# Score products of three batch pairs: two products of 32 columns in place of one of 64

### What does this kernel compute?

```python
q = _l2norm(q)
k = _l2norm(k)
kb = k * beta[..., None]
# (batch, head, chunk, 32, 32)
A = jnp.where(tri, 0.0, -jnp.einsum('bhncd,bhnmd->bhncm', kb, k))
# A is inverted as (I - A), then, chunk after chunk:
def step(S, inp):
    qi, ki, ui, wi = inp
    attn = jnp.where(tri_s, 0.0, qi @ jnp.swapaxes(ki, -1, -2))
    u_i = ui - wi @ S
    o = qi @ S + attn @ u_i
    S = S + jnp.swapaxes(ki, -1, -2) @ u_i
    return (S, o)
```

### What does the change do?

Each block's product with 64 columns (32 of the keys, 32 of the queries) becomes two products with 32 columns, first the keys' for all four heads, then the queries' for all four. The columns of PSUM that they write are the same, the operands too, and the half is still signalled by its last instruction. It holds for pairs 1, 2 and 3; pair 0 is made by `scores_first`, which isn't touched.

```diff
                 bank = bank_of(QB, "masked", u * 2 + half + 1)
-                ins = chunks(range(8 * half, 8 * half + 8), lambda m: bank, 64, lambda q, m: kq_t[q, 0, m, :],
-                             lambda q, m: kq_t[q, 0:2 + u % 2:1 + u % 2, m, :])
+                for m in range(8 * half, 8 * half + 8):
+                    for k in (0, 1 + u % 2):
+                        ins = heads(bank, 64 * m % 512 + C * (k > 0), C, lambda q: kq_t[q, 0, m, :], lambda q: kq_t[q, k, m, :],
+                                    start=True, stop=True)
                 ins.then_inc(s["g_done"], 1)
```

### Where does the old version spend its time?

The page is one execution under the profiler, slowest core; times in us unless marked ns, Lnnn a source line. Parts: engine busy times, 40 slices in busy tenths (PEclk is TensorE's granted clock), DMA queues, the critical chain, the costliest instruction groups (busy, mean ns, idle before and its releaser), DMA issues.

```text
span 383.5 us, 14706 instructions
## 1 busy us (share of the span) xinstructions
PE 324.1 (85%) x6387; PEld 243.8 (64%) x6387; DVE 251.8 (66%) x590; ACT 150.9 (39%) x271; POOL 141.5 (37%) x236
## 2 busy tenths in 40 slices
PE   8897987779797778887588998989987579779996
PEld 8443555666644665455467785777865458667886
DVE  2969866632377966959948484496878664622756
ACT  1432724102146123540135655634676245632221
POOL 3768105017304131896232726117306544005200
PEclk9998999675989559955559999978999699969999
DMA  7611020141420125121315042231211332101100
GB/s 240 201 29 17 11 35 5 58 72 42 90 56 4 58 67 109 38 39 39 107 58 127 3 71 72 72 97 46 79 28 36 103 97 63 56 27 48 29 27 27
DMA packets 59325, 23.83 MB, mean 62 GB/s; under 512 B 36864, under 2 KB 57088, under 8 KB 59136
## 3 DMA queue, kind: packets, MB, share of 16 engines
q1 hardware_dynamic: 51744, 14.26, 15.9%
q10 hardware_dynamic: 5984, 5.51, 4.5%
q0 software_dynamic: 1536, 3.15, 2.8%
HBM read 13.40 MB, written 9.50 MB: 60 GB/s over the span
## 4 chain that ended last, share of the span: by engine, by line
PE 63%; DVE 15%; issue 8%; DMA 6%; ACT 4%; POOL 2%; SPq 1%; DVEq 0%; ACTq 0%; POOLq 0%
PE psum L558 21%; PE psum L742 8%; PE psum L679 6%; PE psum L611 4%; PE psum L768 4%; PE psum L704 3%; PE psum L895 2%; PE psum L753 2%; DMA x_sb<-in_x 2%; PE psum L598 2%; DMA t<-t_d 2%; PE psum L797 2%; PE psum L805 2%; DMA t_d<-t_it 2%; PE psum L729 1%
## 5 line engine op out<-in xcount | busy, mean ns | idle before, releaser
L437 POOL TENSOR_TENSOR rn<-ss,mh 128x16 f32<-128x16 f32 x8 | 24.9, 3129 | 43.1 <-DVE ss L1253 41.6
L497 POOL DMA_INDIRECT back<-yg_d,slots x24 | 23.1, 963 | 41.0 <-issue 41.0
L485 POOL DMA_INDIRECT xg_d<-cen,slots x24 | 24.4, 1019 | 34.4 <-DVE slots L1434 26.4
L558 PE MATMUL psum<-v_hc,toep_room 32*32 32x64 f32 x768 | 26.3, 282 | 6.7 <-issue 6.7
L768 PE MATMUL psum<-w_sb,v_room 128*128 x180 | 27.2, 297 | 4.0 <-ACT v_room L1033 3.5
L768 PEld LDWEIGHTS psum<-w_sb,v_room 128*128 128x128 f32 x180 | 24.6, 206 | 6.4 <-issue 5.6
L1470 DVE TENSOR_TENSOR v_room<-toep_room,psum 128x512 f32<-128x512 f32 (+1 forms) x24 | 15.6, 650 | 19.1 <-ACT toep_room L1026 19.1
L558 PEld LDWEIGHTS psum<-v_hc,toep_room 32*32 32x32 f32 x768 | 21.3, 128 | 9.5 <-issue 9.5
L475 POOL TENSOR_TENSOR g<-gm,mh 128x16 f32<-128x16 f32 x4 | 11.7, 2927 | 40.1 <-DVE gm L1589 40.1
L558 PE MATMUL psum<-vb,t_t 32*32 32x32 f32 x512 | 15.1, 213 | 9.9 <-issue 6.9
L558 PEld LDWEIGHTS psum<-vb,t_t 32*32 32x32 f32 x512 | 12.1, 122 | 16.5 <-issue 16.1
(11 more groups left out here) (268 smaller groups left out, 891.0 us busy)
## 6 DMA issues: line engine op xcount, KB each, us to landing
xg<-xg_d SPq DMA_DIRECT2D x12, 256.0 KB, 3.0
v_room<-in_w ACTq DMA_DIRECT2D x8, 256.0 KB, 2.9
xg_d<-back ACTq DMA_DIRECT2D x8, 256.0 KB, 2.2
toep_room<-in_toep SPq DMA_DIRECT2D x1, 1536.0 KB, 12.3
yg_d<-wvc SPq DMA_DIRECT2D x6, 256.0 KB, 2.3
a_d<-a_hc SPq DMA_DIRECT2D x4, 256.0 KB, 3.2
t<-t_d SPq DMA_DIRECT2D x4, 256.0 KB, 3.5
w_sb<-in_w ACTq DMA_DIRECT2D x4, 256.0 KB, 2.9
```

Of the source, the lines that this page charges most:

```text
L437: pool.tensor_tensor(rn[:, a, :], ss[:, a, :], mh[:, 0:M], ALU.pow).then_inc(s["rn_ready"], 1)
L485: pool.indirect_dma_start(xg_d[b % 2][:, :], to, cen2[:, j, :], None).then_inc(s["scattered"], 16)
L497: pool.indirect_dma_start(back[:, k, j, :], None, yg_d[c % 2][:, :], of).then_inc(s["gathered"], 16)
L558: ins = pe.matmul(bank[q, col:col + n], lhs(q), rhs(q), skip_group_check=True, **kw)
```

### How long did it take before?

| | |
|---|---|
| median of 3 runs | 387.61 us (385.5 to 391.06) |
| profiled execution, its own time | 385.5 us |
| its span | 383.5 us |
| PE (matmul) busy | 324.1 us, 85%, 6387 instructions |
| PEld (weight load) busy | 243.8 us, 64%, 6387 instructions |
| DVE busy | 251.8 us, 66% |
| ACT busy | 150.9 us, 39% |
| POOL busy | 141.5 us, 37% |
| chain that ended last: PE, DVE, issue | 63%, 15%, 8% |
| DMA queue of kind "instruction" | 51 packets, 0.84 MB |

### Did it help?

Change in run time: +2.9%.

| | before | after |
|---|---|---|
| median, 6 runs each | 386.56 us (384.31 to 391.06) | 397.01 us (395.34 to 397.86) |
| ratio, 95% interval | | 1.029 (1.025 to 1.034) |
| span of the profiled execution | 383.5 us | 395.4 us |
| PE busy, matmuls | 324.1 us, 6387 | 331.4 us, 6771 |
| DVE, ACT, POOL busy | 251.8, 150.9, 141.5 us | 251.6, 151.0, 141.3 us |

What follows compares the result with a forecast made beforehand. The prediction took TensorE's stream of small products, limited by instruction supply, as the bound: 1.5 us execution + 3 + 1 + 2.5 us for pairs 1, 2 and 3 = 8, less about 1, so 7 us; 394.5 us, range 389 to 401.

Steps and rivals of the forecast that it cites:

- The supply of instructions bounds the dense stretches: At TensorE's small products under the scans, 31 to 32 ns each, the number of products counts more than their columns.
- Pair 1, 3 us for the supply: Its scores lie in the stretch with the stops, all on the path: 128 more products cost 3 us.
- Pair 2, "which leaves time to catch up: 1 us": Its scores lie between scan steps that wait for other engines by turns, so 128 more products cost only 1 us.
- Pair 3's first half ahead of the longest "stop": Before the 3.79 us stop at 188 us, 64 more products cost 2 us; with the partly hidden second half, 2.5 us.
- The products as such, 1.5 us for six halves: Executing the split score halves costs 0.1 to 0.5 us a half, 1.5 us for six, apart from instruction supply.
- One us swallowed by later waits: Later waits on other engines absorb about 1 us of the 8 us sum.
- The way to no slowdown: Stops only change places, split halves fill time already lost, ending near 388 us; chance of within 2% was 0.55.

### Why was the prediction right in direction and range, and wrong in some of its steps?

The main cause of the 10.5 us: TensorE gets its instructions in blocks of 256 (128 matmuls with their weight loads), one about every 4 us in the dense stretches (those of 32x32 products under the scans; a pair's stretch is the time between the same two pieces of work around its scores), and the change adds three blocks' worth, five sixths of it where the kernel already used instructions about as fast as they came. Adding 64 products that write nothing of use (128 matmuls, 128 weight loads) at pair 2's scores made that stretch as long with 2 columns (26.92 us) as with 32 (26.89 us), against 22.4 to 24.4 us in four kernels without them. The same instructions added behind large matmuls ran in 1.28 us without a stop, and that kernel took 0.998 of the time before (0.991 to 1.004). The clock was 1.00 there and 0.52 to 0.56 at pair 2's scores, which at most doubles the 1.28 us. The Trainium skill says of this in "Runtime: NRT & Kernel Launch", section "Instruction fetch mechanics", that the sequencer fetches blocks of 256 instructions, the next while the current one runs, and that the cost of a boundary is mostly hidden. The trace agrees on the 256, with 128 matmuls from stop to stop. It does not agree on "hidden" for 32x32 products: TensorE needed 2.3 to 3.0 us for a block that took 3.7 to 4.0 us to come.

- **The supply of instructions bounds the dense stretches, and the count matters more than the columns: right.** The prediction read this from 31 to 32 ns for each matmul and from the idle time without a releaser. 128 at 31 ns are 4.0 us, and the measured distance between stops was 3.7 to 4.0 us. That this idle time is "nearly all" without a releaser was too much, though: of TensorE's 24.0 us of idle time at the small products 5.0 us were waits for ScalarE and a DMA, and the longest of the 17 stops without a releaser was not supply either (below).
- **Pair 1, 3 us for the supply and 0.5 us as its part of the execution: about right.** Its stretch took 3.4 us more in the mean of the kernels with it split, at a lower clock (0.57 to 0.63 against 0.65 to 0.80), so a part may be the clock's. Leaving pair 1 out of the change saved 2.8 us by the medians (395.24 to 392.46 us). Split alone it showed no slowdown beyond the interval (0.991 to 1.004), which fits worse. In the execution that was profiled the projections behind it ran at a granted clock of 0.95 and took 32.1 us, against 33.3 to 34.6 us at 0.85 to 0.90 without the split; that this holds for the other executions is not shown.
- **Pair 2, "which leaves time to catch up: 1 us": wrong, the main mis-sized term.** Its stretch grew by 4.2 us in the mean, 5.2 us in the two kernels compared first, with 1.0 us more of busy time. With only this pair split the kernel took 1.015 of the time before (1.010 to 1.021), though the medians are just 2.3 us apart. There was no time to catch up. From 124.34 to 146.70 us the kernel before issued 746 matmuls in 22.36 us, 30 ns each, the pace of delivery, and that is an average that includes all the short waits for ScalarE between the scan's steps. So I read it that the stops had vanished behind those waits while the reserve of instructions had not grown; no trace shows the reserve itself. The prediction had this number, 31 ns, and used it for the bound but not for the slack.
- **Pair 3's first half ahead of the longest "stop", with half of 64 x 31 ns or more to pay: wrong.** The 3.79 us ahead of pair 2's scan were not supply. The scan's first product reads `t_t`, which VectorE's addition into the inverse writes, and waits for it. The timeline of VectorE and of TensorE in the kernel before:

```profile
187.17 0.68 DVE L1619 TENSOR_TENSOR t_t<-psum,t_t 128x512 f32<-128x512 f32 x1
```

```profile
187.96 0.43 PE L558 MATMUL psum<-vb,t_t 32*32 32x32 f32 x16 [3.79 <-issue]
```

  and in the kernel after:

```profile
197.78 0.68 DVE L1621 TENSOR_TENSOR t_t<-psum,t_t 128x512 f32<-128x512 f32 x1
```

```profile
198.56 0.43 PE L558 MATMUL psum<-vb,t_t 32*32 32x32 f32 x16 [2.75 <-issue]
```

  TensorE starts 0.1 us behind VectorE's end both times. The profile writes "issue", but the wait is for VectorE, which was held by its own list (the mixing of pair 1's paths, at L1576 to L1582, came first). So the added 64 matmuls only shortened an idle time that was lost anyway, and the stretch stayed at 12.0 us. What pair 3 cost came behind it. The next block was used up earlier and a stop of 2.17 us appeared at 203.11 us; that stretch grew by 2.3 us in the mean, and by 1.3 us against the kernels at a like clock. The forecast for this pair was near by luck: 2.5 us for the supply and a sixth of the 1.5 us of execution for each half were put down, 3 us in all, a part of it for the wrong half.
- **The products as such, 1.5 us for six halves: not separated.** TensorE's busy time in the stretches of the three pairs grew by 2.9 us together, but execution runs while the next block is on its way, so the runs give it no share of its own.
- **One us swallowed by later waits: not seen.** From the output projection in pair 2's scan to the end the kernel took 180.7 us before and 181.0 us after, and the parts add up to 9.9 us where the whole is 10.5 us.
- **The way to no slowdown, the stops only changing their places: true of one half in six.** It needs idle time of another cause to fill. Only the first half of pair 3 had it.

So the direction held, and 397.0 us lies in the range of 389 to 401. The size was 10.5 us where 7 were forecast. By the means of the stretches pair 2 is 2.7 us of the gap (4.2 us where 1 us and 0.5 us of execution were put down), the microsecond that nothing swallowed is 1.0 us, and pair 3 takes off 0.7 us. That carried the result over the 2% for which the chances were put at 0.42.

### What carries over to other kernels?

Where an engine runs many small instructions, divide instructions by time over the whole stretch, waits included. If that is near the densest pace seen between stops (here 128 matmuls in 4 us), there is little slack, and each added matmul with its weight load costs about that pace: here 3.7 to 4.5 us for 128, 29 to 35 ns each, with 2 columns as with 32. The same instructions cost little behind a few large matmuls (10 ns each here), and nothing ahead of a wait that another engine sets. And read "issue" idle time with care: if it stays at the same product whatever the count of instructions before it, and ends right behind another engine's instruction, it is a wait for that engine.

### What was not expected of the hardware?

Of matmuls with 32x32 weights, 128 added ones with 2 columns of data made the stretch as long as 128 with 32 columns (26.92 and 26.89 us). And 128 matmuls of 32 columns, four heads side by side, ran in 1.28 us at the full clock when their instructions were there, three times faster than instructions came in the dense stretches (3.7 to 4.0 us for 128), where the clock was half of that and the engine was busy for 2.3 to 3.0 us of them.
